# Scores of the first query tile from 128 key columns in place of 256, in a fused attention layer

**Profiler page.** The page is one execution under the profiler, slowest core; times in us unless marked ns, Lnnn a source line. Parts: engine busy times, 40 slices in busy tenths (PEclk is TensorE's granted clock), DMA queues, the critical chain, the costliest instruction groups (busy, mean ns, idle before and its releaser), DMA issues.

```text
span 1440.2 us, 27672 instructions
## 1 busy us (share of the span) xinstructions
PE 1399.4 (97%) x9826; PEld 1272.0 (88%) x9826; DVE 1156.5 (80%) x2756; ACT 1200.4 (83%) x2539; POOL 996.8 (69%) x573
## 2 busy tenths in 40 slices
PE   6889999999999999999999999999999999999997
PEld 4779999998899999998898999998889999999987
DVE  5768898885778888887677889887677888888887
ACT  3568898997789988898788889899778988888886
POOL 6886777777667767768665777767765777666750
PEclk9899999999999999999999999999999999999999
DMA  9851222212333222221333222221233322221100
GB/s 258 247 132 44 69 58 63 63 48 63 74 97 89 78 63 63 63 54 25 78 99 91 66 67 62 63 64 49 63 74 88 86 59 64 63 63 48 37 24 31
DMA packets 47438, 107.61 MB, mean 75 GB/s; under 512 B 9429, under 2 KB 17926, under 8 KB 47302
## 3 DMA queue, kind: packets, MB, share of 16 engines
q1 hardware_dynamic: 43840, 94.80, 25.8%
q0 software_dynamic: 3296, 11.01, 2.7%
q10 hardware_dynamic: 166, 0.03, 0.0%
HBM read 49.71 MB, written 9.96 MB: 41 GB/s over the span
## 4 chain that ended last, share of the span: by engine, by line
PE 85%; ACT 6%; DVE 3%; POOL 3%; DMA 1%; issue 1%; SPq 1%; DVEq 0%; POOLq 0%; ACTq 0%
PE turn L1500 16%; PE ring L1445 11%; PE u_ps L1518 8%; PE ring L1477 8%; PE ring L1475 8%; PE ring L1476 8%; PE u_ps L1519 8%; PE o_ps L1538 4%; PE o_ps L1539 4%; PE ring L1458 2%; PE ring L1384 2%; ACT probs L763 2%; PE ring L1390 1%; POOL k_rope L348 1%; DVE probs L1034 1%
## 5 line engine op out<-in xcount | busy, mean ns | idle before, releaser
L1034 DVE TENSOR_SCALAR_CACHE_REDUCE probs<-ring,c_t 128x1024 f32<-128x1024 f32 (+7 forms) x512 | 413.9, 809 | 103.3 <-PE ring L1477 99.2
L1044 DVE TENSOR_TENSOR probs_lo<-turn,probs_hi 128x512 fp32r<-128x512 f32 (+1 forms) x640 | 401.3, 630 | 68.9 <-ACT probs_hi L772 64.0
L772 ACT ACTIVATE probs_hi<-turn 128x512 fp32r<-128x512 f32 (+1 forms) x640 | 350.6, 550 | 111.6 <-PE turn L1500 105.9
L763 ACT ACTIVATE probs<-probs,row_min 128x1024 f32<-128x1024 f32 (+7 forms) x512 | 394.3, 771 | 11.6 <-DVE probs L1034 9.1
L1500 PE MATMUL turn<-ident,probs 128*128 128x128 f32 x2304 | 385.5, 275 | 6.0 <-ACT probs L763 3.7
L1500 PEld LDWEIGHTS turn<-ident,probs 128*128 128x128 f32 x2304 | 285.7, 140 | 31.8 <-ACT probs L763 9.1
L1518 PE MATMUL u_ps<-probs_hi,kv_nat 128*128 128x256 f32 x1152 | 313.5, 302 | 0.0
L1519 PE MATMUL u_ps<-probs_lo,kv_nat 128*128 128x256 f32 x1152 | 289.1, 280 | 0.0
L1475 PE MATMUL ring<-k_hi,q_hi 128*128 128x512 f32 (+2 forms) x768 | 279.8, 364 | 0.0
L1477 PE MATMUL ring<-k_hi,q_lo 128*128 128x512 f32 (+2 forms) x768 | 263.6, 343 | 0.0
L1476 PE MATMUL ring<-k_lo,q_hi 128*128 128x512 f32 (+2 forms) x768 | 262.9, 342 | 0.0
(11 more groups left out here) (225 smaller groups left out, 2585.2 us busy)
## 6 DMA issues: line engine op xcount, KB each, us to landing
swapped<-k_rope SPq DMA_DIRECT2D x128, 128.0 KB, 2.3
wv<-wv_scratch SPq DMA_DIRECT2D x62, 256.0 KB, 4.0
wp<-wp_scratch SPq DMA_DIRECT2D x62, 192.0 KB, 3.5
wp<-wp_scratch SPq DMA_DIRECT2D x31, 256.0 KB, 3.1
swapped<-q_y SPq DMA_DIRECT2D x62, 128.0 KB, 2.3
swapped<-q_x SPq DMA_DIRECT2D x62, 128.0 KB, 2.4
k_hi<-qb_kv_hi SPq DMA_DIRECT2D x16, 256.0 KB, 3.4
k_lo<-qb_kv_lo SPq DMA_DIRECT2D x16, 256.0 KB, 5.0
```

The lines of the kernel that those rows point to most:

```text
L763: act.activation(p, p, ACT.Exp, scale=-1.0, bias=row_min[:, r:r + 1], accum_out=row_sum[:, g % 4, w, h:h + 1]).then_inc(exp_ready, 1)
L772: act.activation(probs_hi[:, r % 4, 0:width], turn[r % 2][:, 0:width], ACT.Identity).then_inc(turned_hi, 1)
L1034: dve.tensor_scalar(probs_of(g, w, h), ring[slot_of(entry)][:, KEY_COLUMN[qt]:KEY_COLUMN[qt] + keys], c_t[b % 2][:, qt, ds(pair * 2 + h, 1 ...
L1044: dve.tensor_tensor(probs_lo[:, r % 4, 0:width], turn[r % 2][:, 0:width], probs_hi[:, r % 4, 0:width].bitcast(F32), ALU.subtract).then_inc ...
```

**Old kernel.**

- median of 3 runs: 1447.4 us
- profiled execution, its own time: 1442.03 us
- its span in the trace: 1440.2 us
- granted clock of TensorE, mean: 0.994
- TensorE busy (products): 1399.4 us, 97%
- TensorE busy (weight loads): 1272.0 us, 88%
- ScalarE busy: 1200.4 us, 83%
- VectorE busy: 1156.5 us, 80%
- GpSimd busy: 996.8 us, 69%
- share of TensorE in the chain that ended last: 85%

**Task.**

```python
q = jnp.concatenate([queries_c, queries_r], axis=-1)
k = jnp.concatenate([keys_c, keys_r], axis=-1)
scores = jnp.einsum('bhqd,bhkd->bhqk', q, k) * (1.0 / np.sqrt(HD + RD))
causal = jnp.triu(jnp.ones((s, s), dtype=bool), k=1)
scores = jnp.where(causal[None, None], jnp.float32(-1000000000.0), scores)
probs = jax.nn.softmax(scores, axis=-1)
ctx = jnp.einsum('bhqk,bhkd->bhqd', probs, values)
```

**Modification.** The least width of a chunk of keys is no longer 256. Only query tile 0 had a chunk below that, so its chunk `(0, 256)` becomes `(0, 128)`. The three products of its two items per step are then 128 columns wide; that is 32 x 2 x 3 = 192 products. The mask and what VectorE reads of the slot (128 columns) stay as they are, and so do the order, the waits and the chunks of all other tiles.

```diff
-KEY_CHUNKS = {qt: [(c, max(256, min(HALF, (qt + 1) * P - c))) for c in range(0, (qt + 1) * P, HALF)] for qt in range(NT)}
+KEY_CHUNKS = {qt: [(c, min(HALF, (qt + 1) * P - c)) for c in range(0, (qt + 1) * P, HALF)] for qt in range(NT)}
 KEY_CHUNKS[4] = [(0, 384), (384, 256)]
```

**After the run.** About level: a run takes 0.21% less time than it did.

The kernel after takes 1443.99 us, the median of 20 runs (1440.93 to 1449.81), against 1447.45 us for the kernel before in 20 runs (1444.52 to 1450.35). The ratio is 0.9979 with a 95% interval of 0.997 to 0.9989: 1.6 to 4.3 us less. The forecast was 1464 us.

A forecast was written before the change was run, and what follows sets the result against it. The prediction took TensorE to bound the kernel where the change acts. 192 x (0.215 - 0.12) = 18 us more, less about a tenth taken back by waits, left 17 us more: 1464 us, range 1444 to 1469 us.

The forecast's parts named there:

- TensorE bounds the stretch: Where the change acts, TensorE is 97% busy over the span, and the chain that ended last runs through it for 85%.
- only these 192 products change: On TensorE's path only the cost of 192 products changes; VectorE and ScalarE already work on 128 columns and keep their work.
- a narrow fp32r product falls back to the float32 price of 0.215 us: Tile 0's products at 128 columns cost 0.215 us instead of 0.12 us each: 192 products, 18 us more.
- a short product behind a four-byte weight load hardly gets below what 256 columns cost: Instructions of 80 and 16 columns, each with its own weight load, take 0.11 us each; 256 columns cost about 0.12 us.
- strongest way to the other side: Tile 0's narrow products keep the fp32r pace, bound by weight loads at 0.11 us: 2 us back, ending at 1445.5 us.
- TensorE's waits would take back a tenth: TensorE's few waits near tile 0's items take back about a tenth of the 18 us loss, leaving 17 us.

**Why the prediction was wrong.**

**The cause of the outcome.** The 192 products that compute the first query tile's scores each load 128 columns of four-byte weights first, and such a load takes about 0.11 us. At 256 columns a product took 0.12 us and just hid the load; at 128 columns the columns would take half of that, but the load then sets the pace. So halving the columns shortened an item of three products by 0.039 us only, 2.5 us over 64 items, and the kernel came out 1.6 to 4.3 us faster (ratio 0.9979). With 192 or 16 columns in place of 128 the gap between products that had to wait for their weights stayed at 0.11 us. With 64 weight columns in place of 128 it fell to 0.06 us at the same 128 streamed columns.

The Trainium skill's page "TensorE: Matmul & The Clock Gate", section "LDWEIGHTS (loading the stationary operand)", gives a load about columns / 1.2 ns, whatever the number of rows; by that formula 128 weight columns are estimated at 107 ns and 64 at 53 ns. The traces agree: a load sets a gap of 0.11 us at 128 weight columns, and its record lasts 0.19 us there and 0.13 us at 64. The gap of 0.06 us at 64 weight columns shows only that the load takes no longer than that, as 128 streamed columns alone would take as much. The same page of the Trainium skill, in "Weight-path perf modes — Fast Weight Load (FWL) and DoubleRow", says that the faster way of loading weights isn't used for FP32. The trace points the same way for fp32r, the four-byte type of these products: its load records of 128 columns last 0.19 us, those of the bfloat16 mask 0.10 us.

**That TensorE bounds the stretch, and that only these 192 products change: right, but with less behind it than it seemed.** The products number 9826 in both profiles. That TensorE is 97% busy in both doesn't show the bound by itself, since waiting for weights is counted as busy. What shows it is that cutting all 320 chunks of 512 columns into 384 and 128 made the kernel 45.5 us slower, nearly the whole sum of the added gaps (an estimate of 48 us). Right behind the items of tile 0, though, TensorE also waits for ring slots, as told below.

**That a narrow fp32r product falls back to the float32 price of 0.215 us: wrong, and this is the step that failed.** It was taken from plain float32 products, which go as two instructions of 0.216 us for 256 columns (0.43 us for both is 3.6 times the 0.12 us of an fp32r product, not four times). No fp32r product narrower than 256 columns stood in the trace, so nothing in it tied the two together. Measured, narrow fp32r products that load 128 weight columns come 0.11 us apart, whether they have 16, 128 or 192 columns. With every 512-column chunk cut into 384 and 128 columns, which makes 960 such products, the kernel lost 45.5 us; the float32 price would have cost 154 us.

**That a short product behind a four-byte weight load hardly gets below what 256 columns cost: right, and it should have carried the forecast.** The rows of plain float32 products with 80 and 16 columns showed 0.11 us each, a bound from this very kernel. So did the transposes of probabilities right behind the item of tile 0, which stream 128 columns of float32 behind 128 weight columns, one instruction each, and were overlooked: the first of three starts at 725.42 in the trace before, and the mask's product behind the third starts 0.32 us later, which is 0.107 us for each.

```profile
725.74 0.22 PE L1458 MATMUL ring<-mask_bf,ident_bf 128*128 128x128 bf16 x1
```

The prediction had this bound as its strongest way to the other side, with 192 x 0.01 = 2 us and 1445.5 us, but put a chance of 0.62 on a slower kernel. It measured 1443.99 us.

**That TensorE's waits would take back a tenth: too little, by the traces.** The step was stated for a loss (18 us less a tenth is 16 us, not 17; the total of 1464 us stands). For the gain that came, the waits took back more. In 27 of 62 items the mask's weight load behind the transposes waits for ScalarE to read its ring slot, and there the item gains only 0.017 us; the other items gain 0.049 to 0.055 us. The mean of 0.039 us is about a quarter below these. No run took this wait away, so its share is read from the traces and not shown by a run. By the records, 0.073 us is gained up to the first transpose and 0.039 us at the next wide product; part of the difference is only a matter of when a start is recorded, since the second product is put down as started while its weights are still on their way.

**What to carry to other kernels.**

Price a product in a dense stream at the longer of its columns and its weight load, each read from gaps between starts. With four-byte weights of 128 columns, widening a product from 16 to 192 streamed columns cost next to nothing here, and narrowing it from 256 to 128 brought 0.039 us for three. So cut chunks such that no piece falls below about 256 columns: 256 + 256 cost 5.0 us where 384 + 128 cost 45.5 us.

A price for a form that the trace doesn't hold should come from the rows nearest in mechanism, here the short products behind four-byte loads, not from wide products of another type.

And a gain on the busiest engine arrives only as far as the next wait leaves room: with 64 weight columns an item gained 0.146 us where no ring slot was waited for, and 0.026 us where ScalarE's read of the slot came last.

**What the runs showed of the hardware.**

- Products of four-byte tiles with 128 weight columns come 0.11 us apart at 16, 128 and 192 columns, 0.12 us at 256 and 0.23 us at 512, at a mean granted clock of 0.99. With 64 weight columns, 128 columns come 0.06 us apart.
- The record of a four-byte weight load lasts 0.19 us for 128 columns and 0.13 us for 64; that of 128 bfloat16 columns lasts 0.10 us.
- A short product's record can start before its weights are there: behind a product of 16 columns the next is recorded after 0.03 us, and it lasts 0.26 us where the first, whose weights were there, lasts 0.17. Busy time thus holds waiting for weights, which no idle column shows: TensorE was 97% busy whether these products had 16 or 256 columns.
